# Mean embedding and projection: products from tile 3's join on leave PSUM by VectorE, with the bias added there

## The edit

One constant: from product `joined[3]` = 35 on, instead of from `joined[5]` = 65 on, all products leave by VectorE. In between the even products left by ScalarE before. `by_act` decides for each product about the thin matmul, the engine of the eviction and the bias loads; the bias block of one more step (34 instead of 33) is loaded as a broadcast.

```diff
     ON_PE, DIAGS = ((0, FAST), (18, FAST), (24, FAST)), 4
     RAW_MORE, MORE_LOADS = 2, 16
-    ACT_TILES, BOTH_TILES = 3, 5
+    ACT_TILES, BOTH_TILES = 3, 3
     PART_AT = (0, 32, 64)
```

## What the kernel has to compute

```python
valid = sequence_ids < emb_table.shape[0]
safe_ids = jnp.where(valid, sequence_ids, 0)
seq_emb = emb_table[safe_ids] * valid[..., None]
denom = jnp.maximum(valid.sum(axis=1, keepdims=True), 1.0)
user_repr = seq_emb.sum(axis=1) / denom
logits = user_repr @ proj_w + proj_b
```

## Where the time went without the edit

| what | value |
|---|---|
| time, median of 3 runs | 645.39 us |
| profiled execution, its own time | 644.73 us |
| its span | 643.0 us |
| granted clock, mean | 0.992 of full speed |
| TensorE busy | 613.1 us (95%) |
| VectorE busy | 401.3 us (62%) |
| ScalarE busy | 145.3 us (23%) |
| evictions by VectorE (L587) | 150, mean 677 ns |
| evictions by ScalarE (L392) | 50, mean 587 ns, from 58.6 to 265.8 us |
| thin matmuls (L784) | 50, mean 386 ns from start to modelled end |
| share of the chain of waits, L779 matmuls | 82% |

### Profiler output for the unedited kernel

How to read it: one execution, slowest core, us unless ns; L and a number is a source line. 1 busy time by engine, 2 the same in 40 slices (tenths; PEclk the granted TensorE clock), 3 DMA queues, 4 the chain that set the end, 5 groups by cost and what they waited for, 6 DMA issues and landing times.

```text
span 643.0 us, 7576 instructions
## 1 busy us (share of the span) xinstructions
PE 613.1 (95%) x2614; PEld 480.1 (75%) x2614; DVE 401.3 (62%) x710; ACT 145.3 (23%) x166; POOL 234.0 (36%) x227
## 2 busy tenths in 40 slices
PE   1978799999999999999999999999999999999997
PEld 0426467777787777788788788888888888888886
DVE  7957958979868798697786454323333333344442
ACT  7605536233231131300200221110011111211210
POOL 5777767777765657577450000000000000000000
PEclk9988899999999999999999999999999999999999
DMA  9888999989999989898693288454555555556632
GB/s 308 283 312 270 385 393 308 379 263 368 299 305 315 301 255 319 246 320 269 220 335 131 96 278 247 149 169 164 176 176 176 175 176 173 169 183 205 222 126 105
DMA packets 76839, 156.77 MB, mean 244 GB/s; under 512 B 9191, under 2 KB 64178, under 8 KB 76794
## 3 DMA queue, kind: packets, MB, share of 16 engines
q1 hardware_dynamic: 59514, 108.76, 49.9%
q0 software_dynamic: 17280, 47.47, 23.1%
HBM read 114.17 MB, written 51.20 MB: 257 GB/s over the span
## 4 chain that ended last, share of the span: by engine, by line
PE 90%; DVE 3%; DMA 2%; issue 2%; POOL 1%; ACT 1%; DVEq 0%; POOLq 0%
PE acc L779 82%; PE turned L735 5%; DMA rows<-in_L_rec_emb_table_dram,index 2%; PE acc L784 2%; POOL rows L334 1%; PE turned L727 1%; PE turned L710 1%; DVE mean L562 0%; DMA ids_sb<-in_r_sequence_ids_dram 0%; DVE top L478 0%; DVE count L599 0%; DVE key L482 0%; ACT w_hi L401 0%; DVE sums L525 0%; PE turned L721 0%
## 5 line engine op out<-in xcount | busy, mean ns | idle before, releaser
L334 POOL DMA_INDIRECT rows<-in_L_rec_emb_table_dram,index x208 | 224.5, 1079 | 90.6 <-issue 52.9
L779 PE MATMUL acc<-w_hi,mean_hi 128*128 128x500 f32 x800 | 227.2, 406 | 0.8 <-ACT mean_hi L407 0.8
L587 DVE TENSOR_TENSOR stage<-acc,bias_sb 128x500 f32<-128x500 f32 x150 | 101.2, 677 | 184.6 <-PE acc L779 184.2
L779 PE MATMUL acc<-w_lo,mean_hi 128*128 128x500 f32 x800 | 214.7, 390 | 0.0
L779 PE MATMUL acc<-w_hi,mean_lo 128*128 128x500 f32 x800 | 214.0, 389 | 0.0
L779 PEld LDWEIGHTS acc<-w_hi,mean_hi 128*128 128x128 f32 x800 | 150.9, 190 | 32.5 <-issue 5.6
L779 PEld LDWEIGHTS acc<-w_lo,mean_hi 128*128 128x128 f32 x800 | 150.9, 189 | 31.4
L779 PEld LDWEIGHTS acc<-w_hi,mean_lo 128*128 128x128 f32 x800 | 150.7, 189 | 31.6 <-DVE mean_lo L567 0.9
L525 DVE SCALAR_TENSOR_TENSOR sums<-rows,mask,sums 128x512 f32<-128x512 f32 x165 | 124.1, 752 | 8.8
L401 ACT ACTIVATE w_hi<-w_raw 128x2000 fp32r<-128x2000 f32 x39 | 72.9, 1875 | 230.1 <-PE acc L779 209.6
L573 DVE TENSOR_TENSOR w_lo<-w_raw,w_hi 128x1000 fp32r<-128x1000 f32 x39 | 46.5, 1193 | 10.3 <-ACT w_hi L401 10.2
(11 more groups left out here) (101 smaller groups left out, 176.9 us busy)
## 6 DMA issues: line engine op xcount, KB each, us to landing
out_dram<-stage SPq DMA_DIRECT2D x200, 250.0 KB, 4.0
w_raw<-in_L_rec_proj_w_dram SPq DMA_DIRECT2D x39, 1000.0 KB, 6.5
bias_sb<-in_L_rec_proj_b_dram SPq DMA_DIRECT2D x33, 250.0 KB, 4.3
raw_at_hi<-in_L_rec_proj_w_dram SPq DMA_DIRECT2D x4, 1000.0 KB, 14.6
raw_at_lo<-in_L_rec_proj_w_dram SPq DMA_DIRECT2D x4, 1000.0 KB, 11.7
rows<-in_L_rec_emb_table_dram,index POOLq DMA_INDIRECT x208, 5.9
ids_sb<-in_r_sequence_ids_dram SPq DMA_DIRECT2D x1, 700.0 KB, 4.7
stage<-in_L_rec_proj_b_dram SPq DMA_DIRECT2D x3, 48.8 KB
```

Of the source, the lines that this page charges most:

```text
L334: return pool.indirect_dma_start(out=dst, out_offset=None, in_=table, in_offset=bass.IndirectOffsetOnAxis(ap=column, axis=0), bounds_check ...
L587: dve.tensor_tensor(stage[:, g % STAGE, r - stores[g][0]], acc[:, r % BANKS, 0:BW], bias_sb[:, i % BIAS], ALU.add).then_inc(s_moved_by_dve, 1)
L779: last = nc.tensor.matmul(bank, first, second, start=part + k == 0, stop=part == 2 and k == K - 1 and not by_act[r])
```

## Timing with the edit

Change in run time: +0.39%.

The changed kernel takes 647.79 us (median of 11 runs, 646.15 to 648.95) against 645.10 us before in the same runs. The ratio is 1.0039, with a 95% interval of 1.0027 to 1.0051: slower by 0.4%, where 643.9 us was forecast. The profiled execution took 645.6 us, with a span of 643.5 us and a mean granted clock of 0.992.

A forecast was written before the change was run, and what follows sets the result against it. The prediction took TensorE to bound the kernel where the change acts. From 645.4 us it took 3.4 for thin matmuls, added 1.5 for joins and 0.4 for VectorE falling behind: 643.9 us, range 642.3 to 646.4 us.

The forecast's parts named there:

- The gain: On TensorE between the joins of tiles 3 and 5: 15 thin matmuls at 0.23 us leave the path, 3.4 us.
- The room: On VectorE in both stretches: idle 9.1 and 6.4 us, so added evictions of 5.4 and 4.7 us fit.
- the term for VectorE falling behind: In the second stretch, nearly filled by evictions and with short semaphore waits: an estimated 0.4 us added.
- The joins: At tiles 4 and 5: VectorE's mean first waits for the third last product; TensorE idles 0.76 us each, 1.5 us together.
- The strongest way to slower: VectorE sums columns late in both stretches, means 2.5 us late, stalls 5 to 6 us, about 647.5 us; slower: 0.17.

## Review

### Why the prediction was wrong

The main cause: with 15 more evictions to make, VectorE forms the means of tiles 4 and 5 too late. In the trace after the change TensorE waits 2.23 us and 2.06 us for them, 4.3 us in all, where it had no such wait before, and the thin matmuls that were taken away were worth 3.0 us. With nothing changed but half the width of 26 of VectorE's column sums, the kernel took 642.97 us instead of 647.79 us, and these waits were down to 0.55 and 0.23 us.

How the lateness comes about differs between the two stretches. From tile 4's mean to tile 5's VectorE sets the pace: in the first trace after the change it waits for no product and no weights there, and the 2.06 us are its own. From tile 3's join to tile 4's it wasn't full. Even after the change it waited there 1.16 us for a product and 2.47 us for the high half of a weight block, which ScalarE could make only when the block had come by DMA. That block was ready 1.6 us later than before, counted from the transposes for tile 3, and a new 250 KB bias load, which belongs to the change, had been issued right behind it. From there on VectorE waited for nothing up to the sequencer's time ahead of the mean. So, as an estimate from these rows, up to 1.6 of the first 2.23 us go with the late block and not with the evictions themselves. With half-wide sums the block came as late (22.09 us after those transposes) and VectorE made up for it, so less work on it is enough to take the stall away. No run moved the bias load alone, and how the first stall divides stays open.

Point by point:

**The gain: 15 thin matmuls at 0.23 us are 3.4 us off the path. Right for TensorE alone.** With the thin matmuls left out and ScalarE still evicting, the kernel took 642.1 us, 3.0 us less than before. But the gain doesn't add to the cost. With VectorE evicting and the thin matmuls kept, the time from the transposes for tile 4 to those for tile 5 was 42.18 us; with them removed it was 42.24 us. The same, because VectorE needs this long in either case. TensorE alone, without thin matmuls and with ScalarE evicting, needed 40.47 us. From tile 3 to tile 4 the two kernels are alike as well (48.19 and 48.12 us), but not for that reason alone: with the thin matmuls kept, VectorE waited 0.29 us for the last product ahead of the mean.

**The room: VectorE is idle for 9.1 and 6.4 us of the two stretches, so 5.4 and 4.7 us of evictions fit, and falling behind costs 0.4 us. This is the step that failed.** The idle time of a whole stretch was taken for room. What counts is room ahead of the deadline, the mean. In the trace before, of the first stretch's 9.1 us of idle time 2.18 us lay behind the mean, where VectorE waited for the next product, and 1.36 us was the sequencer's time ahead of the mean. Another 1.43 and 1.79 us were waits for the high halves of the weights; after the change waits of 1.16 and 2.47 us stood in their places, so the new evictions found hardly any room there. The mean was ready 1.9 us too early, and the window shrinks by what TensorE no longer does. So the term for VectorE falling behind was mis-sized: the stalls of both joins were 4.3 us where 1.5 + 0.4 = 1.9 us was forecast. That the added bias load could delay anything was put at nothing.

**The joins: TensorE idles some 0.76 us at each, because VectorE has to wait for the third last product before it. A real wait, but not the one that ended last.** At tile 4's join VectorE came to that product's eviction 1.5 us after the product had ended, and at both joins it started this eviction with no idle time. With just these two products left to ScalarE the stalls were still 2.24 and 1.93 us, and the kernel took 646.4 us. Where VectorE was relieved, it did wait for that product again (0.65 and 1.38 us), and stalls of 0.55 and 0.23 us remained. Putting the last three evictions behind the mean didn't help either (647.7 us): TensorE then waited for the low half of the mean instead.

**The strongest way to slower** was named as means some 2.5 us late, with 5 to 6 us of stalls and 647.5 us. That is what happened in kind, with 4.3 us of stalls and 647.8 us; it was given a chance of 0.17, and the range stopped at 646.4 us.

**The size.** In the first trace after the change the way from the transposes for tile 3 to those for tile 6 grew by 136.84 - 135.83 = 1.0 us, while the median of the time grew by 2.7 us. The part ahead of tile 3's transposes happened to be 0.6 us shorter in that trace than before. A second trace of the same kernel, close to its median, has 137.93 us, 2.1 us more than before: the same late means, and behind one stall of 2.85 us the granted clock fell to 0.50, an average of 0.72 and 0.71 over the next two windows of 3 us, which cost about 1.4 us. By the Trainium skill, page "TensorE: Matmul & The Clock Gate", section "Part 1: The HAM clock gate", the clock is throttled by default and activity releases it; the matmuls at half rate behind this stall agree with that. Over all recorded executions the mean granted clock was 0.988 after the change (18 of them) and 0.992 before (32), which points the same way. But such a fall isn't needed for a time like this: the kernel with three evictions behind each mean took 647.7 us at a mean clock of 0.992, and its trace has no fall at these joins. How much of the 2.7 us the clock makes in each execution was not measured.

### What to carry to other kernels

Idle time of an engine isn't room for work: count only the idle time ahead of its next deadline, without waits that the new work doesn't shorten, and take off what the change removes from the other engine, since this shortens the window as well. Then ask what else the change moves, here a 250 KB bias load next to a weight block that the helper engine waits for. If the helper engine becomes the one that sets the pace of a stage, the saving on the first engine is worth nothing there, not merely less. A quick check is to compare the distance between two deadlines with the work that each engine has between them, start to start.

### What the runs showed of the hardware that was not expected

The granted clock of TensorE can fall to half after an idle time of 2 to 3 us. It fell after 2.85 us in one trace and after 1.93 us in the kernel that kept two products on ScalarE, and it didn't fall after 2.23, 2.06 and 2.24 us in others, so the length alone didn't decide. Each fall lasted about 3 us and cost about 1.4 us: in the second case, too, transposes to third group took 268.05 - 264.33 = 3.72 us instead of 2.31.

Column sums on VectorE that need each other's result start 0.85 us apart (221.22 and 222.07 us in the trace after), but a sum with an eviction put between it and the next sum takes 0.66 + 0.58 = 1.24 us (216.70, 217.36, 217.94 us). The eviction, 676 ns long by its mean, adds only 0.39 us there.
